# Selection weights of a two-layer image network stored one by one, and y added further ahead

**Profiler page.** One profiled execution on the slowest core, in us unless ns is written; L12 is line 12 of the kernel. 1 busy time (PEld: TensorE's weight loads), 2 busy tenths in 40 slices (PEclk: granted clock), 3 DMA queues, 4 the chain that ended last, 5 costly groups with the idle time before them and its releaser, 6 DMA issues. The chain is left out here.

```text
span 5122.6 us, 77282 instructions
## 1 busy us (share of the span) xinstructions
PE 4349.1 (85%) x15969; PEld 2402.9 (47%) x15969; DVE 4026.2 (79%) x12736; ACT 1733.7 (34%) x3883; POOL 2081.0 (41%) x2516
## 2 busy tenths in 40 slices
PE   8999999999999999999988856777777777844777
PEld 4444444444444444444433325555565555622333
DVE  8999999999999999999986755877878787841444
ACT  2222222222222222222216744555555555620000
POOL 3333333333333333333320006777777777730000
PEclk9999999999999999999998977889898998967666
DMA  2333333333333333333339996878777787759999
GB/s 75 110 103 100 108 95 109 93 109 92 111 93 108 107 96 111 92 107 95 109 92 373 394 397 223 254 224 250 232 242 244 234 251 223 249 177 353 367 413 383
DMA packets 497497, 973.40 MB, mean 190 GB/s; under 512 B 111216, under 2 KB 113712, under 8 KB 484848
## 3 DMA queue, kind: packets, MB, share of 16 engines
q1 hardware_dynamic: 492528, 960.58, 57.6%
q0 software_dynamic: 4608, 9.58, 0.8%
HBM read 530.62 MB, written 439.35 MB: 189 GB/s over the span
## 5 line engine op out<-in xcount | busy, mean ns | idle before, releaser
L546 PE MATMUL psum<-basis,herm 128*128 128x512 f32 x4608 | 2146.5, 593 | 0.0
L546 PEld LDWEIGHTS psum<-basis,herm 128*128 128x128 f32 x4608 | 820.6, 191 | 737.0 <-issue 671.4
L702 DVE SCALAR_TENSOR_TENSOR basis<-z,basis 128x512 f32<-128x512 f32 x1792 | 1127.6, 676 | 0.0
L597 ACT ACTIVATE z<-psum 128x512 f32<-128x512 f32 x256 | 152.8, 597 | 1938.0 <-PE psum L532 1938.0
L625 POOL TENSOR_TENSOR rstd<-var_eps,minus_half 128x4 f32<-128x4 f32 x512 | 680.3, 1329 | 40.2
L623 POOL TENSOR_TENSOR var_eps<-moments,eps_t 128x4 f32<-128x4 f32 x256 | 141.0, 551 | 1339.7 <-DVE moments L680 908.6
L1060 PE MATMUL psum<-band,blur_in 128*128 128x320 f32 (+4 forms) x2944 | 656.2, 376 | 0.0
L1060 PEld LDWEIGHTS psum<-band,blur_in 128*128 128x128 f32 x2944 | 535.1, 207 | 111.2 <-issue 21.2
L1103 ACT ACTIVATE blur_in<-blur_in,shift_c,root 128x128 f32<-128x128 f32 x1024 | 421.3, 482 | 393.3 <-POOL shift_c L1172 393.2
L675 DVE BATCH_NORM_STATS2 sub_stats<-psum 128x6 f32<-128x128 f32 x2048 | 451.6, 281 | 2.9 <-PE psum L563 1.7
L1168 POOL TENSOR_TENSOR root<-var_sum,half 128x8 f32<-128x8 f32 (+1 forms) x263 | 424.4, 1614 | 1.7 <-POOL minus_c L1162 0.6
(11 more groups left out here) (140 smaller groups left out, 5295.9 us busy)
## 6 DMA issues: line engine op xcount, KB each, us to landing
chunk<-wx_dram SPq DMA_DIRECT2D x40, 2048.0 KB, 19.7
token_dram<-tokens SPq DMA_DIRECT2D x256, 260.0 KB, 5.3
x_in<-in_x_dram SPq DMA_DIRECT2D x256, 256.0 KB, 3.0
x_dram<-x SPq DMA_DIRECT2D x256, 256.0 KB, 2.0
rstd_rows<-rstd_dram SPq DMA_DIRECT2D x256, 256.0 KB, 3.5
wx_dram<-wx SPq DMA_DIRECT2D x32, 2048.0 KB, 6.6
y_dram<-chunk SPq DMA_DIRECT2D x32, 2048.0 KB, 18.8
x_ring<-x_dram SPq DMA_DIRECT2D x256, 256.0 KB, 4.5
```

Source lines behind the costliest of these rows:

```text
L546: mm = pe.matmul(p_conv[c % 2][:], herm[:, k, :], basis[:, c % 2, k, :], start=(k == 0), stop=(k == DEG))
L702: dve.scalar_tensor_tensor(basis[:, k, d, :], z2[:, k, :], float(CENTRE[d]), basis[:, k, d - 2, :], ALU.subtract, ALU.mult).then_inc(basis ...
```

**Starting point.**

| | before |
|---|---|
| median of 3 runs | 5118.37 us (5114.72 to 5118.91) |
| the profiled execution | 5124.5 us, span 5122.6 us |
| PE busy | 4349.1 us (85%) |
| DVE busy | 4026.2 us (79%) |
| ACT busy | 1733.7 us (34%) |
| POOL busy | 2081.0 us (41%) |
| read from and written to HBM | 530.62 MB, 439.35 MB |

**Task.**

```python
# layer 0: x = x + herm_conv(ln_c(x)); t = tokens(x); t = t + rnn(ln_t(t))      # y is the rnn's output
# layer 1:
x = x + blur4x4(_ln_c(x))                                    # depthwise
t = tokens(x); n = _ln_t(t)                                  # n: [B=32, S=4096, D=128]
logits = einsum('bsd,ed->bse', n, gate_w) + gate_b           # E = 64 experts
probs = softmax(logits, axis=1)                              # over the 4096 tokens
vals, idx = top_k(probs.transpose(0, 2, 1), 8)               # 8 tokens for each image and expert
gathered = take_along_axis(n, flat_idx)                      # [B, 8, E, D]
pooled = einsum('bked,bke->bed', gathered, topv)
out = ffn_of_each_expert(pooled)                             # D -> 512 -> 128, gelu
weighted = einsum('beo,bke->bkeo', out, topv)
t = t + zeros.at[:, flat_idx].add(weighted)
```

**Patch.**

- **y and the loads.** POOL adds y to tile c+9, where it was c+7. The x tile is loaded for c+11 (c+9 before) and y six steps earlier in the pair. SyncE's pipeline therefore starts 38 steps before tile 0.
- **Gate products.** PE makes them for tile c-4 at the end of its step; before, for c-6 at the start. DVE takes the logits at c-5, at odd steps; before c-6, at even steps. The steps of the selection move one earlier.
- **The matrix prob.** Marking, masks and the store of the matrix are gone. SyncE stores zeros to all of `prob_dram` in stage A, 128 stores of 256 KB. In stage C POOL writes exp(logit) of the eight chosen tokens of each row there with eight indirect DMAs of 128 elements of 4 bytes, two at each of four steps. The gathers too are issued two at a step, one step ahead of the scatters. DVE makes the flat addresses (`spot`) beside `row`.

```diff
@@ stage C: where the steps lie @@
-        LOGITS_AT = {(2 * q + 6) % PT: q for q in range(IMG_TILES)}
+        LOGITS_AT = {(2 * q + 5) % PT: q for q in range(IMG_TILES)}
...
-        PART_TOP_AT = {9: 0, 13: 1, 1: 2, 5: 3}
-        MASK_AT = {9: 0, 10: 1, 11: 2, 12: 3}
-        TOP_AT, EXP_AT, PLACE_AT, MARK_AT, GATHER_AT, CHOSEN_AT, SUM_AT, POOLED_AT, STORE_AT = 5, 6, 6, 8, 8, 12, 13, 14, 14
+        PART_TOP_AT = {8: 0, 12: 1, 0: 2, 4: 3}
+        TOP_AT, EXP_AT, PLACE_AT, SCALE_AT, GATHER_AT, SCATTER_AT, CHOSEN_AT, SUM_AT, POOLED_AT = 4, 5, 5, 7, (7, 8, 9, 10), (8, 9, 10, 11), 11, 12, 13
@@ sync_a, in the step @@
+                if has(0) and c % 2 == 0:
+                    part = c % (2 * IMG_TILES) // 2 * TOK
+                    dst = (prob_dram[c // (2 * IMG_TILES), :, part:part + TOK] if isinstance(r, int) else
+                           prob_dram[bass.ds(r + c // (2 * IMG_TILES), 1), :, part:part + TOK].rearrange("a p n -> p (a n)"))
+                    sp.dma_start(dst, zeros[:]).then_inc(prob_zeroed, 16)
@@ sync_c, in the step @@
-                if has(9) and c >= -1:
-
-                    if not isinstance(r, int) or c >= 7:
-                        wait_c(sp, gated, r, c - 7)
-                        sp.sem_inc(passed, 1)
-                    load(r, c + 9)
-                if has(PT - c % PT) and c % PT < IMG_TILES and c >= 0:
-
-                    if not isinstance(r, int) or c >= PT:
-                        wait_c(sp, x2_ready, r, c // PT * PT - 1)
+                if has(11) and c >= -3:
+
+                    if not isinstance(r, int) or c >= 5:
+                        wait_c(sp, gated, r, c - 5)
+                        sp.sem_inc(passed, 1)
+                    if not isinstance(r, int) or c >= -3:
+                        wait_c(sp, x2_ready, r, c + 3)
                         sp.sem_inc(passed, 1)
-                    load_y(r, c // PT + 1, c % PT)
-                pair, m = pair_of(r, c)
-                if pair is not None and m == STORE_AT:
-                    sp.wait_ge(masked, 4 * pair + 8)
-                    sp.sem_inc(passed, 1)
-                    dst = (prob_dram[pair, :, :] if isinstance(r, int)
-                           else prob_dram[bass.ds(pair, 1), :, :].rearrange("a p n -> p (a n)"))
-                    sp.dma_start(dst, prob[:]).then_inc(prob_stored, 16)
-
-            pipeline(sp, step, 2 * PT, PT, 9, PT)
+                    load(r, c + 11)
+                d = c + 6
+                if has(PT - d % PT + 6) and d % PT < IMG_TILES and d >= 0:
+
+                    if not isinstance(r, int) or d >= PT:
+                        wait_c(sp, x2_ready, r, d // PT * PT - 1)
+                        sp.sem_inc(passed, 1)
+                    load_y(r, d // PT + 1, d % PT)
+            pipeline(sp, step, 2 * PT, PT, 38, PT)
@@ tensor_c, moved from the start of the step to behind the blur @@
-                if has(-6) and c % 2 == 0:
+                if has(-4) and c % 2 == 0:
 
-                    n = c - 6
+                    n = c - 4
                     wait(pe, logits_ready, r, n // 2 - 1, unroll=PT)
                     for img in range(2):
                         wait_c(pe, x3_ready, r, n + img)
                         pe.matmul(p_gates[img * E:(img + 1) * E, :], gates_c[:], x_ring[:, (n + img) % PT, :],
                                   start=True, stop=True).then_inc(gated, 1)
@@ gpsimd_c @@
-                if has(7):
+                if has(9):
 
-                    n = c + 7
+                    n = c + 9
...
-                if pair is not None and m == GATHER_AT:
-
-                    alone(pool, row_ready, pair + 1)
-                    for k in range(4):
-                        alone(pool, token_stored[k], 16 * 4 * (pair + 1))
-                    if not isinstance(pair, int) or pair:
-                        alone(pool, pool_turned, 2 * pair + 1)
-                    for k in range(8):
+                if pair is not None and m in GATHER_AT:
+                    part = GATHER_AT.index(m)
+
+                    if part == 0:
+                        alone(pool, row_ready, 2 * pair + 2)
+                        for k in range(4):
+                            alone(pool, token_stored[k], 16 * 4 * (pair + 1))
+                        if not isinstance(pair, int) or pair:
+                            alone(pool, pool_turned, 2 * pair + 1)
+                    for k in range(2 * part, 2 * part + 2):
                         pool.indirect_dma_start(
                             out=chosen_rows[:, k, :], out_offset=None, in_=token_dram[(c // PT - 1) % 2][:, :],
                             in_offset=bass.IndirectOffsetOnAxis(ap=row[:, k:k + 1], axis=0)).then_inc(rows_landed, 16)
+                if pair is not None and m in SCATTER_AT:
+                    part = SCATTER_AT.index(m)
+
+                    if part == 0:
+                        alone(pool, weight_exp, pair + 1)
+                    for k in range(2 * part, 2 * part + 2):
+                        pool.indirect_dma_start(
+                            out=prob_dram.rearrange("q p n -> (q p n)").unsqueeze(1),
+                            out_offset=bass.IndirectOffsetOnAxis(ap=spot[:, k:k + 1], axis=0),
+                            in_=weight_raw[:, k:k + 1], in_offset=None).then_inc(scattered, 16)
@@ vector_c, select @@
                     dve.max_index(place[:], top8[:], logits[:, slot, :]).then_inc(top_step, 1)
-                    dve.wait_ge(top_step, 3 * pair + 2)
+                    dve.wait_ge(top_step, 2 * pair + 2)
+                    base = line_base[:, pair:pair + 1] if isinstance(pair, int) else line_base[:, bass.ds(pair, 1)]
+                    dve.tensor_scalar(spot[:], place[:], base, None, ALU.add).then_inc(row_ready, 1)
                     dve.tensor_scalar(row[:], place[:], image_base[:], None, ALU.add).then_inc(row_ready, 1)
-                if m == MARK_AT:
-
-                    alone(dve, exp_ready, 2 * pair + 2)
-                    dve.match_replace(logits[:, slot, :], top8[:], logits[:, slot, :], LOW).then_inc(top_step, 1)
...
-                if m in MASK_AT:
...
-                    dve.scalar_tensor_tensor(prob[:, at], logits[:, slot, at], LOW, prob[:, at], ALU.is_equal, ALU.mult)\
-                       .then_inc(masked, 1)
...
@@ vector_c, in the step @@
-                if has(-6) and c % 2 == 0:
-
-                    n = c - 6
+                if has(-5) and c % 2 == 1:
+
+                    n = c - 5
```

More of the change, by code:

```diff
@@ L146, in metaformer @@
         bn_tmp = sb("bn_tmp", [P, 4], scope=scope_a)
+        zeros = sb("zeros", [P, TOK], scope=scope_a)
         scope_a.close()
@@ L308, in metaformer @@
         row = sb("row", [P, 8], U32, scope=scope_c)
+        weight_raw = sb("weight_raw", [P, 8], scope=scope_c)
         weight = sb("weight", [P, 8], scope=scope_c)
+        line_base = sb("line_base", [P, PAIRS], scope=scope_c)
+        line_base_i = sb("line_base_i", [P, PAIRS], I32, scope=scope_c)
+        spot = sb("spot", [P, 8], U32, scope=scope_c)
         chosen_rows = sb("chosen_rows", [P, 8, ROW], scope=scope_c)
@@ L352, in metaformer @@
         exp_inv_ready = sem("exp_inv_ready")
-        masked = sem("masked")
-        prob_stored = sem("prob_stored")
+        base_set = sem("base_set")
+        prob_zeroed = sem("prob_zeroed")
+        scattered = sem("scattered")
         token_stored = [sem(f"token_stored{i}") for i in range(4)]
@@ L363, in metaformer @@
         pooled_ready = sem("pooled_ready")
-        LOGITS_AT = {(2 * q + 6) % PT: q for q in range(IMG_TILES)}
+        LOGITS_AT = {(2 * q + 5) % PT: q for q in range(IMG_TILES)}
         QUARTER = T // 4
-        PART_TOP_AT = {9: 0, 13: 1, 1: 2, 5: 3}
-        MASK_AT = {9: 0, 10: 1, 11: 2, 12: 3}
-        TOP_AT, EXP_AT, PLACE_AT, MARK_AT, GATHER_AT, CHOSEN_AT, SUM_AT, POOLED_AT, STORE_AT = 5, 6, 6, 8, 8, 12, 13, 14, 14
+        PART_TOP_AT = {8: 0, 12: 1, 0: 2, 4: 3}
+        TOP_AT, EXP_AT, PLACE_AT, SCALE_AT, GATHER_AT, SCATTER_AT, CHOSEN_AT, SUM_AT, POOLED_AT = 4, 5, 5, 7, (7, 8, 9, 10), (8, 9, 10, 11), 11, 12, 13
         def pipeline_c(eng, step):
-            pipeline(eng, step, 2 * PT, PT, 7, PT)
+            pipeline(eng, step, 2 * PT, PT, 9, PT)
         def wait_c(eng, s, r, c, **kw):
@@ L386, in coming_pair @@
             m = c % PT
-            pair = 2 * r + c // PT - (1 if m < 6 else 0)
+            pair = 2 * r + c // PT - (1 if m < 5 else 0)
             return (pair if not isinstance(r, int) or 0 <= pair < PAIRS else None), m
@@ L473, in sync_a @@
                 sp.sem_inc(wx_stored[k], 16)
+            sp.wait_ge(ones_set, 9)
+            sp.sem_inc(passed, 1)
             def store(tiles, slots, ready, stored, r, n):
@@ L512, in sync_a @@
             pipeline(sp, step, U, 8, 5, 3)
+            sp.wait_ge(prob_zeroed, 16 * (TILES // 2))
             for k in range(2):
@@ L519, in tensor_a @@
             pe.wait_ge(weights_loaded, 80)
-            pe.wait_ge(ones_set, 8)
```

(81 more changed lines are left out.)

**Outcome.** Change in run time: +3.7%.

The changed kernel takes 5,302.88 us (5,298.53 to 5,306.83), against 5,118.64 us before: a ratio of 1.0368, with an interval of 1.0355 to 1.0381. It is 184 us slower, where 38 us less was forecast.

A forecast was written before the change was run, and what follows sets the result against it. The prediction took POOL, at 84 us a pair, as the token stage's floor and expected 87 us a pair. 5,118 - 40 saved + 3 lost gave about 5,080 us, with a range from 5,005 to 5,150 us.

The forecast's parts named there:

- that term: Token stage: logits one tile earlier while their row of roots is sent for as late as before; 3 us lost.
- The scatters' price: Token stage, POOL: eight scatters a pair at the price of a gather, 8 x 1.3 = 10.4 us.
- the floor: Token stage: POOL becomes the fullest engine, needing about 71 + 2 + 10.4 = 84 us a pair.
- The gain from marking and masks: Token stage: match-replace (4.4 us) and four masks (1.25 us each) removed, 9.4 us of DVE a pair, plus a 2 MB store.
- PE's wait for the tile with y: Token stage: PE's largest wait, for x_ring from POOL, 179 us in 1,024 or 16 us a pair, should nearly go.
- the zeros in the convolution stage: Convolution stage: 128 stores of 256 KB should cost nothing, at most 3 us.
- What is behind the last addition of the blur: The last pair's tail: about as long as before, with scatters in place of masks and store.
- The other side: Token stage: POOL no longer hides its waits, DVE stops for the row; 92 us a pair, 5,158 us; slower 0.20.
- the 40 us that were to be gained: Token stage: 87 us a pair expected where 89.5 were, 2.5 us x 16 = 40 us saved.

**Why the prediction was wrong.**

**The main cause is that the logits are made one tile earlier, while the row of roots that they are multiplied with is sent for as late as before.** The forecast counted 3 us for this. The changed kernel took 5,302.9 us against 5,118.6. With the order half of the change alone (y two tiles further ahead, its loads, gate products and logits earlier; the old masks, store and gathers kept) the kernel took 5,294.7 us against 5,114.8, which is 180 of the whole change's 184 us. The same kernel with the row's wait taken away (logits times a tile of ones) took 5,071.7 us, against 5,127.8 for the kernel before beside it. The changed kernel itself, without that wait, took 5,177.4 us, 125 less. DVE's idle time ahead of the logits was 75.3 us in the kernel before, 273.8 with the order half alone and 281.4 with the whole change.

The step that failed is the size of that term: 3 us were put in, and with the order half alone the kernel lost 180. SyncE asks for the row after the tile of its own step is added and stored, and it lands about 7 us after that tile was ready: 2.1 us until the request is issued (3714.2 to 3716.3 in the trace; in 1.3 of them SyncE waits for the roots to land in DRAM), 1.1 us for two issues and 3.6 us to land. With the logits two tiles later these 7 us lay beside two tiles of DVE's work, 9.3 us from that tile to the logits in a round of the trace before. With one tile they stand open: DVE waited for the row 48 times in 1,024 us, against 17 before. The next request waits for the next addition of DVE, so a late row delays the row after it; with this fits that SyncE, with the order half alone, stood 274 us in 1,024 for DVE's tiles, against 119 before. The forecast had read DVE's old wait for the row, 25 us in 1,024, as what the wait costs, and not as a sign of how little slack there was to take away. No run sent for the row earlier, so how much of the loss that would undo is open. The Trainium skill, page "DMA: Bandwidth & Descriptors", section "Rules for kernel authors", says to issue a DMA early and to wait on its semaphore late, so that the fixed cost overlaps. The traces agree: the waiting point moved one tile towards the issue, and DVE's wait for the row rose from 25.2 to 127.9 us in 1,024. The Trainium skill, in the section "Anatomy of one DMA — SWDGE (gpsimd) path" of the same page, gives about 2.0 us fixed plus the bytes over 436 GB/s for the GpSimd path, by which 128 KB would take 2.3 us, an estimate. The median landing of the rows, which SyncE sends for on its own path, was 3.6 us in a stage with the DMA engines 64% busy, and the measurement decides.

**The scatters' price was right, their place was not weighed.** The forecast took 1.3 us each from the gathers, and 0.99 + 0.29 us were measured. It then summed POOL's work over a pair, found 84 us, and called that the floor. POOL's busy time, 769 us in 10.1 pairs, is 76 us, and 80 with the idle time ahead of gathers and scatters; the mean was good. But gathers come two to a tile and scatters two to a tile, and at three tiles of a pair both come together, so such a step takes POOL 8.8 us, with the root of the chosen rows behind the last of the scatters and one step ahead of its use. DVE stood 165.6 us in the whole run for that root, against 9.6 before. Without the scatters the changed kernel took 5,140.3 us, 163 us less. With the same scatters four steps later it took 5,192.9 us, 110 less.

**The gain from marking and masks was there, and was eaten.** The order alone with masks took 5,294.7 us and the changed kernel without scatters 5,140.3: taking out masks, marking and the large store was worth 154 us, close to the 9.4 us a pair that DVE spent on them in the trace before (150 us). This difference also holds the spreading of the gathers over four steps, and no run splits the two. The scatters gave 163 us back. So this half of the change is neutral in sum: 5,302.9 against 5,294.7 us, with ratios of 1.0368 (1.0355 to 1.0381) and 1.0351 (1.0333 to 1.0370) that overlap.

**What held.** PE's wait for the tile with y fell from 179 to 14 us in 1,024, and the zeros in the convolution stage cost nothing that shows (PE busy 2,473.7 of 2,550 us, 2,471.4 before). What is behind the last addition of the blur took as long as before, 593 and 592 us, as forecast. What the shorter wait for y gains by itself cannot be seen while the two new waits stand.

**The other side was named with half of the mechanism and too small a size.** The forecast's way to a slower kernel was POOL, full with 84 us a pair, and DVE stopping for the row of roots at every second tile, with 92 us a pair and 5,158 us, which lay outside its own range (up to 5,150 us). It was 101 us a pair. The stop for the row came, but it did not need POOL's added work: the order half without any scatter has it. The stop for the root of the chosen rows was not named. Each of the two alone cost more than the 40 us that were to be gained (125 and 110 us came back with the one and with the other taken down).

With both waits taken down (logits times ones, scatters four steps later) the kernel took 5,065.7 us, close to the 5,080 forecast, and that nearness is luck: it leaves out the row's wait, which the forecast kept. That it was below the kernel before is not all the change's doing, for the same reason. How much of it a kernel with full logits and an earlier request would keep was not tried.

**What to carry to other kernels.**

When a consumer moves one step earlier in a software pipeline, write down for each of its inputs when it is asked for and when it lands; a transfer whose request is itself tied to the pipeline's pace can become a loop once the slack is gone. A small wait in the old profile, here 25 us in 1,024, can be the sign that the slack is used up; it is not the price of losing it. When work moves to a less busy engine, sum it for each step and not only for the period, and look at what stands right behind the fullest step: here the same eight instructions cost 163 or 53 us by their place.

**What the runs showed of the hardware.**

An indirect DMA that writes 128 single elements of 4 bytes occupies POOL as long as one that gathers 128 rows of 520 bytes: 0.99 us each in the changed kernel, with 0.29 us (20.7 / 72) and 0.26 us (18.5 / 72) of idle time ahead. Eight gathers in a row took 1.04 us each in the kernel before. 32 MB of zeros (128 stores of 256 KB) written beside a PE that is 97% busy did not change PE's busy time in 2,550 us by more than 2.3 us, and the granted clock stayed at 1.00 in that stretch.
